# Layer 3's token stage by blocks of four tiles, and attention weights asked for one stage ahead

### What does this kernel compute?

```python
# 4 layers; x has 2048 tokens of 128, ctx_768 has 616 keys of 96
x = x + tanh(g_xattn[2]) * L2_xattn(layernorm(x), ctx_768)   # 16 heads of 64
x = x + tanh(g_ffn[2])   * L2_ffn(layernorm(x))              # 64 experts
x = x + tanh(g_xattn[3]) * L3_xattn(layernorm(x), ctx_768)   # 8 heads of 128
x = x + tanh(g_ffn[3])   * L3_ffn(layernorm(x))              # 8 experts

def L3_xattn(x, context, Wq, Wk, Wv, Wout, bout):
    q, k, v = heads(x @ Wq), heads(context @ Wk), heads(context @ Wv)
    sim = einsum('hid,hjd->hij', q, k) * 128 ** -0.5
    mean = sim.mean(-1, keepdims=True)
    sim = (sim - mean) * 1.5 + mean
    out = einsum('hij,hjd->hid', softmax(sim), v)
    return merge(out) @ Wout + bout
```

### What does the change do?

Attention weights go to a scratch area (`room`, 4096 columns) that lives through layers 1 to 3 and is shared with the ring of expert weights, so they are requested at the end of the mixture before, after its last expert weights were split; statistics of all but the last block of tokens are taken there too. In layer 3 the values are kept as high and low parts, the bias is added by GpSimd, and a new token stage takes four tiles for each head in turn: GpSimd scales the probabilities, ScalarE keeps the high part of their transposes and VectorE the low part, three products of 512 columns per chunk add all heads into one bank, and this is copied, transposed and added to the tokens once a block.

```diff
@@ moe
+                if weights:
+                    sp.wait_ge(up_split, len(GROUPS))
+                    weights.fetch(sp, a)
...
+                    if weights and t and c == 27:
...
+                        weights.statistics(dve, m.x, range((t - 1) * J, t * J), o.made.did)
+                        o.made.wait()
+                    if weights and t and c == 29:
+                        weights.aggregate(dve, range((t - 1) * J, t * J), o.made.did)
@@ attention
-        with ExitStack() as inner:
-            weights = attention_weights(nc, inner, m, at)
-            attention_tables(nc, m, a, at, keysT, values, weights, o)
-        attention_tokens(nc, m, a, at, keysT, values, o)
...
+        attention_tables(nc, m, a, at, keysT, values, weights, o)
+        (attention_blocks if G == 1 else attention_tokens)(nc, m, a, at, keysT, values, o)
@@ attention_tables
-            @block.sync
-            def _(sp):
-                load_attention_weights(sp, a, at, weights)
...
+                if G == 1:
+                    for n in range(len(products)):
+                        dve.wait_ge(v_high, n + 1)
+                        dve.tensor_tensor(value_rows(values[1], n), value_products(n), value_rows(values[0], n), ALU.subtract).then_inc(v_kept, 1)
+                        if turn_after(n) is not None:
+                            keep_turned(turn_after(n))
+                    return
@@ new: attention_blocks, TensorE
+        def pieces(u, j):
+
+            return (((0, 1), (2, 3), (4,), ()) if u == U - 1 else ((0,), (1,), (2,), (3, 4)))[j]
...
+                def turned(n):
+                    pe.wait_ge(scaled_ready, n + 1)
+                    if n:
+                        pe.wait_ge(low_done, n)
...
+                    for c in range(UCHUNKS):
+                        rows = PART if c < 4 else ULAST
+                        out = ps_a[:, n % 2, c * PART:(c + 1) * PART] if c < 4 else ps_b[0:ULAST, 0:PART]
+                        mm = pe.transpose(out, scaled[:, n % 2, c * PART:c * PART + rows], m.ident[:])
+                        if c >= 3:
+                            mm.then_inc(t_ready, 1)
+
+                def weighted(b, u, chunks):
+                    at_u, g = u * UCHUNKS, b * U + u
+                    if u == 0 and chunks[:1] == (0,) and b:
+                        pe.wait_ge(x_added, b)
+                    pe.wait_ge(low_done, J * (g + 1))
+                    for c in chunks:
+                        rows = PART if c < 4 else ULAST
+                        (v_high, v_low), (p_high, p_low) = ((t[0:rows, at_u + c, :] for t in values),
+                                                            (t[0:rows, g % 2, c, :] for t in (prob_high, prob_low)))
+                        pe.matmul(ps_o[:], v_high, p_high, start=(u == 0 and c == 0), stop=False)
+                        pe.matmul(ps_o[:], v_high, p_low, start=False, stop=False)
+                        mm = pe.matmul(ps_o[:], v_low, p_high, start=False, stop=(u == U - 1 and c == UCHUNKS - 1))
...
+                for n in range(TOTAL):
+                    scores(n + 3)
+                    turned(n)
+                    if former(n):
+                        b, u = former(n)
+                        if pieces(u, n % J):
+                            weighted(b, u, pieces(u, n % J))
+                        if u == U - 1 and n % J == J - 1:
+                            turn_out(b)
+                weighted(BLOCKS - 1, U - 1, tuple(range(UCHUNKS)))
+                turn_out(BLOCKS - 1)
@@ new: attention_blocks, ScalarE (after exponential(n + 2))
+                def keep_high(n):
+                    b, u, j = place(n)
+                    half = (b * U + u) % 2
+                    act.wait_ge(t_ready, 2 * n + 1)
+                    nc.scalar.activation(prob_high[:, half, 0:4, tokens(j)], ps_a[:, n % 2, :].rearrange("p (c t) -> p c t", c=4),
+                                         ACT.Copy).then_inc(high_done, 1)
+                    act.wait_ge(t_ready, 2 * n + 2)
+                    nc.scalar.activation(prob_high[0:ULAST, half, 4, tokens(j)], ps_b[0:ULAST, 0:PART], ACT.Copy).then_inc(high_done, 1)
@@ new: attention_blocks, VectorE (after maxima(n + 3) and over_sum(n + 2))
+                def keep_low(n):
+                    b, u, j = place(n)
+                    half, late = (b * U + u) % 2, n - FREE
+                    dve.wait_ge(high_done, 2 * n + 1)
+                    dve.tensor_tensor(prob_low[:, half, 0:4, tokens(j)], ps_a[:, n % 2, :].rearrange("p (c t) -> p c t", c=4),
+                                      prob_high[:, half, 0:4, tokens(j)], ALU.subtract)
+                    dve.wait_ge(high_done, 2 * n + 2)
...
+                    dve.tensor_tensor(prob_low[0:ULAST, half, 4, tokens(j)], ps_b[0:ULAST, 0:PART],
+                                      prob_high[0:ULAST, half, 4, tokens(j)], ALU.subtract).then_inc(low_done, 1)
@@ new: attention_blocks, GpSimd
+                def scale(n):
...
+                    pool.tensor_tensor(scaled[:, n % 2, :], prob[:, n % 2, :], share[:, n % 4, :].to_broadcast([PART, UNIT]),
+                                       ALU.mult).then_inc(scaled_ready, 1)
```

More of the change, by code:

```diff
@@ L587, in route, with moe @@
             self.route_gelu(dve, t, part, logits)
-def moe(nc, m, a, mix, o):
+def moe(nc, m, a, mix, o, weights):
     E, kind, p, S, N, UPS = mix.experts, mix.kind, mix.prefix, mix.shared, mix.units, mix.ups
@@ L937, with attention @@
 ULAST = UNIT - 4 * PART
-def attention(nc, m, a, at, o):
+def attention(nc, m, a, at, o, weights):
     p, H, DH, G, U = at.prefix, at.heads, at.head_dim, at.G, at.units
@@ L966, in load_attention_weights @@
[L966 to L972, removed]
+        if G == 1:
+            values = [ctx.enter_context(nc.sbuf_tensor(f"{p}_values_{part}", [PART, n_vw * UCHUNKS, DIM], FP32R)) for part in ("high", "low")]
+        else:
+            values = ctx.enter_context(nc.sbuf_tensor(f"{p}_values", [PART, n_vw * UCHUNKS, DIM], FP32))
@@ new lines, in attention, with __init__, statistics, aggregate @@
+        m.semaphores += [weights.qk_in, weights.vo_in, weights.bias_in]
+        attention_tables(nc, m, a, at, keysT, values, weights, o)
+        (attention_blocks if G == 1 else attention_tokens)(nc, m, a, at, keysT, values, o)
+class AttentionWeights:
+    def __init__(self, nc, m, at):
+        per, p = at.heads * at.head_dim // PART, at.prefix
+        self.at = at
+        first = 0
+        for name, width in (("wk", CDIM), ("wq", DIM), ("wv", CDIM), ("wo", DIM)):
+            view = m.room[:, first:first + per * width].rearrange("d (h c) -> d h c", h=per)
+            if name == "wk":
+                self.wk = view
+            elif name == "wq":
+                self.wq = view
+            elif name == "wv":
+                self.wv = view
+            else:
+                self.wo = view
+            first += per * width
+        self.bias = m.room[:, first:first + DIM]
+        self.stats = m.room[:, first + DIM:first + DIM + 6 * TILES].rearrange("p (t s) -> p t s", s=6)
+        first += DIM + 6 * TILES
+        self.moments = m.room[:, first:first + 2 * TILES].rearrange("p (t s) -> p t s", s=2)
+        self.qk_in, self.vo_in, self.bias_in = (nc.alloc_semaphore(name=f"{p}_{n}") for n in ("qk_in", "vo_in", "bias_in"))
+    def statistics(self, dve, x, tiles, did):
+        for i in tiles:
+            did(dve.bn_stats(self.stats[:, i, :], x[:, i, :]))
+    def aggregate(self, dve, tiles, did):
+        for i in tiles:
+            did(dve.bn_aggr(self.moments[:, i, :], self.stats[:, i, :]))
+    def fetch(self, sp, a):
+        flat, p = lambda w: w.rearrange("d h c -> d (h c)"), self.at.prefix
+        sp.dma_start(flat(self.wk), a[p + "_WkT"]).then_inc(self.qk_in, 16)
+        sp.dma_start(flat(self.wq), a[p + "_WqT"]).then_inc(self.qk_in, 16)
+        sp.dma_start(flat(self.wv), a[p + "_WvT"]).then_inc(self.vo_in, 16)
+        sp.dma_start(flat(self.wo), a[p + "_Wo"]).then_inc(self.vo_in, 16)
+        sp.dma_start(self.bias, a[p + "_bo"].rearrange("(o d) -> o d", o=1).to_broadcast([PART, DIM])).then_inc(self.bias_in, 16)
@@ L975, in attention_tables @@
 def attention_tables(nc, m, a, at, keysT, values, weights, o):
     p, H, DH, G = at.prefix, at.heads, at.head_dim, at.G
-    wq, wk, wv, wo, bias, w_in, bias_in = weights
+    wq, wk, wv, wo, bias = weights.wq, weights.wk, weights.wv, weights.wo, weights.bias
+    qk_in, vo_in, bias_in = weights.qk_in, weights.vo_in, weights.bias_in
     GROUPS = H // 4
@@ L991, in attention_tables @@
         w_ready, qk_kept, vo_kept = (sem(n) for n in ("w_ready", "qk_kept", "vo_kept"))
-        k_ready, k_kept, v_ready, v_kept = (sem(n) for n in ("k_ready", "k_kept", "v_ready", "v_kept"))
+        k_ready, k_kept, v_ready, v_high, v_kept = (sem(n) for n in ("k_ready", "k_kept", "v_ready", "v_high", "v_kept"))
         padded_laid = sem("padded_laid")
```

(233 more changed lines are left out.)

36 lines of the change are left out of this document (17 added, 19 removed).

### What does the profiler show before the change?

How to read it: one execution, slowest core, us unless ns; L and a number is a source line. 1 busy time by engine, 2 the same in 40 slices (tenths; PEclk the granted TensorE clock), 3 DMA queues, 4 the chain that set the end, 5 groups by cost and what they waited for, 6 DMA issues and landing times. The chain is left out here.

```text
span 1848.3 us, 27822 instructions
## 1 busy us (share of the span) xinstructions
PE 1670.4 (90%) x9319; PEld 1280.7 (69%) x9319; DVE 1232.1 (67%) x3493; ACT 844.7 (46%) x2018; POOL 321.2 (17%) x321
## 2 busy tenths in 40 slices
PE   5388895898899997999989999997999999989998
PEld 2266563677566665899966666664999999956564
DVE  6978757667466645378757667665888888855553
ACT  3855654555344444565644323223333333355443
POOL 4776651210100000144431000000000000010000
PEclk9598997899999998999999999998999999999999
DMA  3000000000978891000245646621000100021111
GB/s 111 1 13 1 1 1 17 31 1 4 199 150 152 153 152 42 6 1 8 43 155 123 159 86 124 123 63 42 24 1 2 25 1 1 1 92 41 41 40 40
DMA packets 58294, 104.91 MB, mean 57 GB/s; under 512 B 9375, under 2 KB 13447, under 8 KB 58152
## 3 DMA queue, kind: packets, MB, share of 16 engines
q1 hardware_dynamic: 57048, 101.89, 25.4%
q10 hardware_dynamic: 1104, 1.24, 0.3%
HBM read 100.68 MB, written 2.42 MB: 56 GB/s over the span
## 5 line engine op out<-in xcount | busy, mean ns | idle before, releaser
L767 PE MATMUL L_ffn_ps_acc<-L_ffn_hidden,L_ffn_down 128*128 128x512 f32 x640 | 325.6, 593 | 0.7 <-DVE L_ffn_hidden L904 0.4
L1292 ACT ACTIVATE L_xattn_prob<-L_xattn_ps_s,L_xattn_less 128x154 f32<-128x154 f32 (+1 forms) x384 | 195.4, 518 | 271.7 <-DVE L_xattn_less L1331 271.5
L1258 PE MATMUL L_xattn_ps_o<-L_xattn_values,L_xattn_probT 128*128 128x128 f32 (+1 forms) x1920 | 245.8, 275 | 0.5 <-DVE x_tokens L1379 0.5
L1258 PEld LDWEIGHTS L_xattn_ps_o<-L_xattn_values,L_xattn_probT 128*128 128x128 f32 (+1 forms) x1920 | 229.4, 192 | 0.8 <-issue 0.7
L1331 DVE TENSOR_REDUCE L_xattn_less<-L_xattn_ps_s 128x1 f32<-128x616 f32 (+1 forms) x192 | 153.4, 799 | 88.8 <-PE L_xattn_ps_s L263 86.5
L261 PE MATMUL L_ffn_ps_h<-L_ffn_x_high,L_ffn_up_high 128*128 128x512 f32 x224 | 152.5, 681 | 6.6 <-POOL L_ffn_up_low L695 6.6
L888 DVE TENSOR_TENSOR L_ffn_gated<-L_ffn_middle,L_ffn_ps_h 128x512 f32<-128x512 f32 x132 | 90.6, 686 | 96.5 <-PE L_ffn_ps_h L263 56.6
L904 DVE TENSOR_TENSOR L_ffn_hidden<-L_ffn_middle,L_ffn_share 128x512 f32<-128x512 f32 x128 | 88.7, 709 | 96.7 <-ACT L_ffn_middle L837 80.0
L830 ACT ACTIVATE L_ffn_middle<-L_ffn_ps_h 128x512 f32<-128x512 f32 x132 | 77.8, 598 | 164.1 <-PE L_ffn_ps_h L263 162.1
L261 PE MATMUL L_ffn_ps_h<-L_ffn_x_high_odd,L_ffn_up_high 128*128 128x512 f32 x224 | 152.3, 680 | 0.0
L767 PEld LDWEIGHTS L_ffn_ps_acc<-L_ffn_hidden,L_ffn_down 128*128 128x128 f32 x640 | 118.3, 189 | 31.6 <-issue 4.5
(11 more groups left out here) (557 smaller groups left out, 3615.1 us busy)
## 6 DMA issues: line engine op xcount, KB each, us to landing
L_ffn_share<-L_ffn_shares SPq DMA_DIRECT2D x64, 512.0 KB, 11.0
L_ffn_share_rest<-L_ffn_shares SPq DMA_DIRECT2D x64, 512.0 KB, 16.1
L_ffn_share<-L_ffn_shares SPq DMA_DIRECT2D x32, 256.0 KB, 3.4
L_ffn_up<-L_ffn_ups SPq DMA_DIRECT2D x14, 512.0 KB, 5.8
L_ffn_down<-L_ffn_downs SPq DMA_DIRECT2D x6, 512.0 KB, 10.5
L_ffn_down<-L_ffn_downs SPq DMA_DIRECT2D x8, 256.0 KB, 5.1
l_cos<-dft_cos SPq DMA_DIRECT2D x1, 1024.0 KB, 5.6
l_sin<-dft_sin SPq DMA_DIRECT2D x1, 1024.0 KB, 7.6
```

Of the source, the lines that this page charges most:

```text
L767: pe.matmul(ps_acc[:], down(c), hidden[:, n % HIDDEN, :], start=(c == 0), stop=(c == N - 1 and kind != "gelu")).then_inc(hid_used, 1)
L1258: mm = pe.matmul(ps_o[:, 0:DIM], probT[0:rows, n % 2, c, :], values[0:rows, base + c, :], start=(G == 1 or u == 0) and c == 0, stop=(G == ...
L1292: ins = nc.scalar.activation(out, scores, ACT.Exp, bias=less[:, n % 2, g:g + 1], accum_out=total[:, n % 2, g:g + 1])
```

### What were the times without the change?

| what | value |
|---|---|
| median of three runs | 1851.74 us |
| the profiled execution | 1850.07 us, span 1848.3 us |
| TensorE matmul busy | 1670.4 us (90%) |
| VectorE, ScalarE, GpSimd busy | 1232.1, 844.7, 321.2 us |
| layer 3's table stage | 1254.7 to 1291.4 us |
| layer 3's token stage | 1291.4 to 1621.7 us |
| in it from 1300 to 1590 us, busy | TensorE 288.41, VectorE 241.54, ScalarE 102.18, GpSimd 2.37 us |
| in it, means per round | maximum 0.799, exponential 0.775, reading its sum 0.193, reciprocal 0.153, small copy (104x128) 0.281, adding to the tokens 0.349 us |
| granted TensorE clock | 1.00 from 1300 to 1590 us, 0.82 from 1254 to 1292 us |

### Faster or slower?

About level: a run takes 0.38% less time than it did.

The changed kernel took 1844.53 us (median of 14 runs, 1838.98 to 1848.28) against 1851.45 us before: 6.9 us less, ratio 0.9962 with a 95% interval of 0.9954 to 0.9971. It is faster, and inside the range, but by less than half of the 15 us forecast. The profiled executions have spans of 1841.1 and 1848.3 us, 7.2 us apart.

| stage | before, us | after, us | difference |
|---|---|---|---|
| up to layer 2's tables | 699.75 | 700.04 | +0.3 |
| layer 2's tables | 64.12 | 61.52 | -2.6 |
| layer 2's tokens | 176.95 | 177.51 | +0.6 |
| layer 2's experts | 315.01 | 316.33 | +1.3 |
| layer 3's tables | 35.62 | 28.00 | -7.6 |

A forecast was written before the change was run, and what follows sets the result against it. The prediction took layer 3's token stage to be bound by TensorE, with a ring and uneven deal limiting the new rounds. Savings of 4 us there and 11 us from the tables gave 1837 us, between 1822 and 1854.

The forecast's parts named there:

- the 15 us forecast: Whole kernel: 4 us saved in layer 3's token stage and 11 us in the tables, giving 1837 us; chance of faster 0.77.
- the tables: Table stages of layers 2 and 3: early weights and most statistics done early save 11 us.
- the vanished wait on query weights: Ahead of layers 2 and 3: TensorE waits 11.2 us in two waits; about 9 us of it goes.
- a better clock: Key products behind the weight wait, at a lower granted clock before, may gain 2 to 3 us more.
- a ring of transposes, high copy, low subtraction and back: Layer 3's token rounds: next transposes wait until both copies leave the one spare bank; 2.25 to 2.5 us, taken as 2.35.
- a round with two chunks of products: Layer 3's token stage, uneven deal: such a round needs 0.94 + 0.54 + 1.37 = 2.85 us of TensorE.
- the gain per round: Layer 3's token stage: 0.07 us saved in each of 128 rounds, 9 us.
- the new 2.48 us: Mean new round in layer 3's token stage: 3 x 2.35 + 2.85 = 9.9 us in four rounds.
- a mean of 2.54: Layer 3's token stage before the change: 128 rounds of about 2.54 us, bound by TensorE (114 in 290 us).
- filling, tail and expert opening: Layer 3's token stage: longer filling, unhidden tail of 15 products and routing steps inside the ring give back some 5 us.
- The way to slower: Layer 3's ring takes 2.6 us, rounds grow to 2.7: 20 us more against 11 gained, 1861 us; chance of slower 0.14.
- the token stage, forecast at 4 us less: Layer 3's token stage: 9 us saved in the rounds, some 5 us given back, 4 us in the sum.

### Why was the prediction right in the direction and wrong in the size?

The main cause of the measured outcome: the 6.9 us come from asking for the attention weights one stage early, with most statistics taken early too, and the new token stage takes part of that gain away. With the early weights and statistics alone the kernel took 1839.7 us, 12.2 less than before; with the new token stage alone 1855.1 us, 3.2 more than before.

- **Right in the sum, in part by luck: the tables.** Forecast were 11 us: about 9 for the vanished wait on query weights and the earlier statistics, 2 to 3 for a better clock. Measured in the trace: 2.6 us in layer 2's tables and 7.6 in layer 3's, 10.2 in all. They were not spread as thought. In layer 3 TensorE's granted clock was 0.50 behind the wait, and its first 16 key products took 7.73 us; in the profile of the changed kernel the clock was 1.00 and they took 4.41. That was luck in part: with the same tables, and no wait for weights either, the clock was 0.56 over the first 5 us in the run with the wait split and 0.60 in the run with the products dealt evenly, and these products took 6.83 and 7.09 us. So the vanished wait alone does not keep the clock up. In layer 2 the clock fell to 0.50 in both kernels, and the first 16 key products took 7.77 us after the change, 6.44 before.
- **Right: what sets a round.** The prediction named two limits: a ring of transposes, high copy, low subtraction and back, put at 2.35 us, and a round with two chunks of products, put at 2.85 us. They measured 2.33 and 2.83. Both were shown by taking them away: with the wait on the one spare bank split so that four of five transposes pass it, rounds with one chunk took 2.10 us and the kernel 1820.1 us; with a head's products dealt evenly to its four rounds and the ring kept, all ordinary rounds took 2.33 us and the kernel 1833.6.
- **Mis-sized: the gain per round.** The prediction set the new 2.48 us against a mean of 2.54 and counted 9 us for 128 rounds (8, had it not rounded the difference up to 0.07). That mean included rounds that also open the experts and, near the start, one of 4.64 us. Ordinary rounds before took 20.12 / 8 = 2.515 us, and the new ones 2.45 (2.51 in the eight that follow a block's end): about 6 us, not 9.
- **The step that failed: what is given back by filling, tail and expert opening.** The prediction put filling, tail and expert opening together at "some 5 us". They took about 10: 2.6 at the filling (8.13 against 5.51 us to VectorE's first large step on the transposes), 3.4 at the tail (7.06 against 3.70 us from the last such step on), and 3.9 in the 32 rounds with the opening (6.1 against 2.2 us above ordinary ones). The tail could have been summed from rows: 15 products at 0.23 us are 3.45 us. At the filling the granted clock was 0.87, and 1.00 before, so part of the 2.6 may be the clock's. Of the opening's 3.9 us some 1.5 go with two VectorE steps that took 0.94 and 1.40 us beside GpSimd, and 0.41 and 0.42 before. That the rest comes from the opening's steps on VectorE and its table loads on ScalarE, hidden before by slack and now in the ring, is read from the trace and not shown: with the wait split, and the old wait kept in only eight of them, these 32 rounds still took 7.9 us more than ordinary ones. So the token stage, forecast at 4 us less, took 2.7 us more, and that is nearly the whole error.
- **The way to slower** that was named, a ring of 2.6 us, did not come.

Left open: the stages that the change hardly touches differ by 0.3 to 1.9 us between the two profiles. The two parts measured alone add up to 9.0 us (12.2 less and 3.2 more), where both together gave 6.9. In the profiles 2.4 us of this lie in the table stages: 87.1 us with the early weights alone, 89.5 in the changed kernel, where layer 2's first key products took 7.77 us instead of 6.11. The changed kernel's runs also spread over 9 us, those before over 4. One thing that varies is the clock at the start of layer 3's tables: at 1.00 they took 28.0 us in the changed kernel, at 0.56 with the wait split 30.4, and at 0.60 with the even deal 30.7, though these stages have the same work. How much of the spread this makes was not measured.

### What carries over to other kernels?

When an eviction is split over two engines, write down the ring from one use of a bank to the next, hand-overs included, and compare each round with the larger of that ring and the busiest engine, not with a mean of the engine; a wait on a single spare bank belongs in front of the one instruction that writes it, here worth 24.5 us. Price a block scheme's ends as terms of their own: what fills and drains is paid once per stage, at full length. Ask a stage ahead for the weights that a stage begins with: here that, with statistics taken early, gave 12.2 us against waits of 11.2.

### What did the runs show of the hardware that was not expected?

Two steps of VectorE that read two tensors of SBUF each took longer when GpSimd worked beside them. The expert opening in the changed kernel (timeline):

```profile
1425.49 1.22 POOL L1721 TENSOR_TENSOR room<-room,L_xattn_share 128x616 f32<-128x616 f32 x1 [1.66 <-DVE L_xattn_share L1662]
...
1426.04 0.94 DVE L498 TENSOR_TENSOR L_ffn_pair<-L_ffn_pair,L_ffn_earlier 128x256 f32<-128x256 f32 x1
...
1426.66 1.47 POOL L1734 TENSOR_TENSOR L_xattn_x_low<-x_norm_T,L_xattn_x_high 128x512 fp32r<-128x512 f32 x1
...
1427.01 1.40 DVE L499 TENSOR_TENSOR L_ffn_pair<-L_ffn_pair 128x256 f32<-128x256 f32 x1
```

The second step, too, reads two tensors of SBUF; the view leaves out the number that tells them apart. And the same two steps in the kernel before, where GpSimd was idle:

```profile
1426.83 0.41 DVE L493 TENSOR_TENSOR L_ffn_pair<-L_ffn_pair,L_ffn_earlier 128x256 f32<-128x256 f32 x1
1427.27 0.42 DVE L494 TENSOR_TENSOR L_ffn_pair<-L_ffn_pair 128x256 f32<-128x256 f32 x1
```

Steps of 0.41 and 0.42 us took 0.94 and 1.40, and each ended 0.27 to 0.28 us after the GpSimd instruction that ran when it started (1426.71 to 1426.98, 1428.13 to 1428.41 us). The round that they fall in is the longest of the stage, 3.97 us. The low subtraction, with one operand in PSUM, kept its 0.69 us beside GpSimd. The Trainium skill, SBUF — State Buffer (SBUF: two separate sides), says that the port pair which VectorE and GpSimd share is an exclusive lock, for a VectorE operation with two SBUF inputs against a GpSimd one that reads SBUF, held for the whole instruction; the trace agrees, with these numbers.
